# Softmax sums of an attention stage: from products with ones to ScalarE's accumulator

### What is the reference?

```python
x = x + xattn(layernorm(x), ctx, ctx)         # 25088 context rows, sigmoid scores: most of the time
x = x + attn(layernorm(x))                    # the stage that is changed: 256 tokens, 16 heads of 32
x = x + ffn(layernorm(x))                     # 8 experts, one for each token

# attn, with scores of 256 x 256 for each head, causal:
scores = where(causal, -inf, (q @ k.T + q_rope @ k_rope.T) / 8)
w = softmax(scores, axis=-1)
attn = einsum('bhqk,bkhd->bqhd', w, v).reshape(1, 256, 512)
return attn @ W_o
```

### What was edited?

The exponentials also write the sum of their row to a column of `esum` (16 heads, two halves of the queries). For each group, VectorE takes the reciprocal of 2 x 8 columns and copies each over 32 columns of `eexp`; four products of `eexp` with the identity transpose that into bank 7; ScalarE copies bank 7 to `rr`; VectorE multiplies `rr` with bank 6. The products with ones and the reciprocal of 128x512 are no longer there. The new part for a group is placed after the exponentials of its next-but-one step (the last group: after the loop's other work), and before the value products of the group's third step.

```diff
-        one_s = sb("one_s", [P, 32])
+        one_s = sb("one_s", [P, 1])
-        rs = sa("rs", [P, D])
+        esum = sa("esum", [P, 2, 16])
+        einv = sa("einv", [P, 2, 16])
+        eexp = sa("eexp", [P, 2, 8, 32])
+        rr = sa("rr", [P, D])
 ...
-                EX[p, u] = put("scalar", lambda e, c=c: e.activation(
+                h = heads[u + 2 * c]
+                EX[p, u] = put("scalar", lambda e, c=c, h=h: e.activation(
                     w[:, n * c:n * c + n], sbank(p, u)[:, n * c:n * c + n], ACT.Exp,
-                    bias=sm_s[:, k, 4 + c:5 + c], scale=0.125), ...
+                    bias=sm_s[:, k, 4 + c:5 + c], scale=0.125, accum_out=esum[:, qt, h:h + 1]), ...
 ...
         def a_pv(p):
-            for bk in (6, 7):
-                        lhs = v_s[:, kt, 32 * h:32 * h + 32] if bk == 6 else one_s[:]
+                    o = bank(6)[d:d + 32, T * (t % 2) + qt * P:T * (t % 2) + qt * P + P]
+                        o, v_s[:, kt, 32 * h:32 * h + 32], wT[2 * (p % 2) + u][:, c * P:c * P + P],
 ...
+        def a_rep(g):
+            hs = slice(8 * g, 8 * g + 8)
+            m = put("vector", lambda e: e.reciprocal(einv[:, :, hs], esum[:, :, hs]), [EX[3 * g + k, u] for k in range(3)
+                                                                                      for u in range(2)], "rc")
+            m = put("vector", lambda e: e.tensor_copy(
+                eexp[:], einv[:, :, hs].rearrange("p q (h o) -> p q h o", o=1).to_broadcast([P, 2, 8, 32])), [m], "rc")
+            for t in range(2):
+                for qt in range(2):
+                    f = put("tensor", lambda e, t=t, qt=qt: e.matmul(
+                        bank(7)[:, T * t + P * qt:T * t + P * qt + P],
+                        eexp[:, qt, 4 * t:4 * t + 4, :].rearrange("p h o -> p (h o)"), id_s[:],
+                        start=(t, qt) == (0, 0), stop=(t, qt) == (1, 1)), [m, VE] + ([RR[g - 1]] if g else []),
+                        "rr" if (t, qt) == (1, 1) else None)
+            RR[g] = put("scalar", lambda e: e.activation(rr[:], bank(7), ACT.Copy), [f] + ([AE[g - 1]] if g else []), "rr_s")
+
         def a_norm(g):
-            m = put("vector", lambda e: e.reciprocal(rs[:], bank(7)), [PV[3 * g + 2]], "rc")
             AE[g] = put("vector", lambda e: e.tensor_tensor(
-                aT[:, 2 * g:2 * g + 2, :], bank(6).rearrange("p (t n) -> p t n", t=2),
-                rs[:].rearrange("p (t n) -> p t n", t=2), ALU.mult), [m], "ae")
+                aT[:, 2 * g:2 * g + 2, :].rearrange("p t n -> p (t n)"), bank(6), rr[:], ALU.mult),
+                [RR[g], PV[3 * g + 2]], "ae")
 ...
             if p >= 2:
+                if p % 3 == 1:
+                    a_rep((p - 2) // 3)
                 a_pv(p - 2)
                 if p % 3 == 1:
                     a_norm((p - 2) // 3)
```

### What does the profiler show before the change?

The page is one execution under the profiler, slowest core; times in us unless marked ns, Lnnn a source line. Parts: engine busy times, 40 slices in busy tenths (PEclk is TensorE's granted clock), DMA queues, the critical chain, the costliest instruction groups (busy, mean ns, idle before and its releaser), DMA issues.

```text
span 607.1 us, 7646 instructions
## 1 busy us (share of the span) xinstructions
PE 580.2 (96%) x3086; PEld 482.3 (79%) x3086; DVE 455.6 (75%) x416; ACT 374.5 (62%) x401; POOL 2.0 (0%) x8
## 2 busy tenths in 40 slices
PE   7999999999999999999999999999999979956897
PEld 4788888888888888888888888888888838642896
DVE  4877878778787777878777787877878778776443
ACT  5775766767667676766767676676756545751221
POOL 1000000000000000000000000000000000000000
PEclk8999999999999999999999999999999998998799
DMA  8686775877657465565646556465563700000000
GB/s 334 248 311 253 279 262 208 345 268 293 242 202 283 170 253 208 208 243 181 267 179 238 218 199 258 167 269 191 225 225 122 274 4 2 1 1 0 1 1 35
DMA packets 17971, 116.36 MB, mean 192 GB/s; under 512 B 2256, under 2 KB 2704, under 8 KB 4624
## 3 DMA queue, kind: packets, MB, share of 16 engines
q1 hardware_dynamic: 17360, 115.29, 50.3%
q10 hardware_dynamic: 576, 0.59, 0.3%
HBM read 115.35 MB, written 0.52 MB: 191 GB/s over the span
## 4 chain that ended last, share of the span: by engine, by line
PE 92%; DVE 5%; ACT 1%; DMA 1%; issue 1%; DVEq 0%
PE ps L380 44%; PE ps L332 22%; PE ps L349 12%; PE ps L694 4%; PE ps L510 2%; PE ps L719 2%; PE ps L493 1%; DVE rs L642 1%; PE ps L671 1%; DMA x_s<-in_x 1%; PE ps L584 1%; PE ps L636 1%; ACT w L607 1%; PE ps L613 1%; DVE sm_s L599 0%
## 5 line engine op out<-in xcount | busy, mean ns | idle before, releaser
L380 PE MATMUL ps<-nl,zh 128*128 128x512 f32 x392 | 144.7, 389 | 0.2 <-DVE nl L404 0.2
L380 PE MATMUL ps<-nh,zh 128*128 128x512 f32 x392 | 144.7, 390 | 0.1
L380 PE MATMUL ps<-nh,zl 128*128 128x512 f32 x392 | 144.6, 389 | 0.0
L318 DVE TENSOR_TENSOR nl<-rawn,nh 128x2048 fp32r<-128x2048 f32 x48 | 110.0, 2293 | 27.3 <-issue 27.3
L359 ACT ACTIVATE zf<-ps 128x512 f32<-128x512 f32 x98 | 58.7, 599 | 94.8 <-PE ps L349 88.9
L364 DVE TENSOR_TENSOR zl<-zf,zh 128x1024 fp32r<-128x1024 f32 x49 | 60.1, 1226 | 73.0 <-ACT zh L363 73.0
L255 DVE TENSOR_TENSOR tl<-rawt,th 128x2048 fp32r<-128x2048 f32 x47 | 107.4, 2286 | 0.0
L316 ACT ACTIVATE nh<-rawn 128x2048 fp32r<-128x2048 f32 x48 | 91.6, 1908 | 0.0
L253 ACT ACTIVATE th<-rawt 128x2048 fp32r<-128x2048 f32 x47 | 89.6, 1906 | 0.0
L380 PEld LDWEIGHTS ps<-nl,zh 128*128 128x128 f32 x392 | 73.5, 188 | 15.8 <-DVE nl L404 0.6
L380 PEld LDWEIGHTS ps<-nh,zh 128*128 128x128 f32 x392 | 73.5, 188 | 15.7 <-issue 0.5
(11 more groups left out here) (164 smaller groups left out, 626.3 us busy)
## 6 DMA issues: line engine op xcount, KB each, us to landing
rawn<-in_ctxn SPq DMA_DIRECT2D x49, 1024.0 KB, 4.8
rawt<-in_ctxt SPq DMA_DIRECT2D x48, 1024.0 KB, 5.7
wd_s<-in_wd SPq DMA_DIRECT2D x2, 1024.0 KB, 8.3
wu_s<-in_wu SPq DMA_DIRECT2D x1, 2048.0 KB, 7.7
wg_s<-in_wg SPq DMA_DIRECT2D x1, 2048.0 KB, 7.5
rawt<-in_ctxt SPq DMA_DIRECT2D x2, 512.0 KB, 6.3
wv_s<-in_wvt SPq DMA_DIRECT2D x1, 1024.0 KB, 7.6
wq_s<-in_wq SPq DMA_DIRECT2D x1, 1024.0 KB, 8.0
```

What stands on the lines that cost most here:

```text
L318: Nl[b] = put("vector", lambda e: e.tensor_tensor(nl[b % 2][:], rawn[b % 2][:], nh[b % 2][:], ALU.subtract), [n_ld[b], Nh[b]] + [AV[k] for ...
L380: AV[b] = put("tensor", lambda e, z=z, n=n, i=i, j=j, r=r: e.matmul(bank(4 + r), z[:, j * T + r * P:j * T + r * P + P], n[:, j * D:(j + 1) ...
```

### What were the times without the change?

| What | Value |
|---|---|
| Median of three runs | 607.85 us |
| The profiled execution's own time | 608.87 us |
| Its span | 607.1 us |
| Mean granted clock of TensorE | 0.983 |
| TensorE matmul busy | 580.2 us (96%) |
| VectorE busy | 455.6 us (75%) |
| ScalarE busy | 374.5 us (62%) |

### What happened to the run time?

Run time stayed within half a per cent, down by 0.34%.

The changed kernel took 604.52 us (median of 20 runs, 602.99 to 608.04) against 606.96 us (median of 20 runs, 606.39 to 608.84) for the kernel before on the same chips: a ratio of 0.9966, 95% interval 0.9951 to 0.9980.

A forecast was written before the change was run, and what follows sets the result against it. The prediction took the attention stage's serial chain as the limit, with TensorE setting the pace between its ends. Gains of 3.4 us against costs of 3.7 us came out near zero: 607.7 us, range 605.4 to 610.0.

The forecast's parts named there:

- the layernorm and experts behind the stage only shift: After the attention stage: the code there only moves in time, so the sum has no gain or cost for it.
- the accumulator: Attention stage exponentials: each sum costs an estimated 0.2 us (0.1 overlap lost, plus a short read); costs total 3.7 us.
- side branch: Attention stage: if each exponential's sum costs 0.1 us or less, the gain mostly stays, near 605.5 us.
- the gain at the end: Last group, from last transpose to multiply: 5.4 us become 3.0 us, a gain of 2.4 us.
- the middle: First group's reciprocal, on the chain ahead of the next maxima: of 3.3 us only 1.0 comes back.
- the products would stand ahead of the scores: Middle of the stage: the multiply waits for products placed ahead of the next scores, part of why only 1.0 us returns.
- ScalarE's copy would be held up by four exponentials: Middle of the stage: the multiply waits for this copy, queued behind four exponentials, part of why only 1.0 us returns.
- The sum for the stage: Whole attention stage: gains of 3.4 us against costs of 3.7 us, net near zero.

### Why the prediction missed: it saw the chain of the stage, not the clock of the products behind it

The forecast was 607.7 us, range 605.4 to 610.0; the kernel took 604.52 us against 606.96 us before, 2.4 us less. The main cause of the measured outcome is TensorE's clock. The removed reciprocal of 128x512 had left TensorE idle for 4.2 us just ahead of the output projection, and the projection then ran at a mean clock of 0.68 to 0.71 and took 5.2 to 5.4 us. With the change it takes 3.74 us at 1.00: 1.5 to 1.7 us gained in code that the diff does not touch. Shown in both directions: four useless products in the kernel before, during that reciprocal, bring the projection to 3.74 us and the kernel from 607.50 to 605.13 us with the stage unchanged; a useless reciprocal in the changed kernel brings back 5.44 us and a kernel of 610.13 us, 2.6 us slower than the kernel before where the change is 2.4 faster; of these 5.1 us the reciprocal's own path is 3.4 and the projection 1.7. The attention stage itself (from its first scores to the projection) became only 0.95 to 0.97 us shorter. The page "TensorE: Matmul & The Clock Gate" of the Trainium skill says in Part 1 that a gate passes either half or all of the clock's pulses, depending on how busy the engine has been; the traces agree: inside the slow projection the granted clock is 0.50 from 548.0 to 551.0 us and 1.00 from 551.5 us.

Point by point:

- **Failed: "the layernorm and experts behind the stage only shift", with no term for the projection.** The forecast's sum ended at the multiply and took the projection behind it as unchanged. The kernel before had the sign in plain view: a projection of eight records in 5.41 us on its chain, at a granted clock of 0.68, behind 4.2 us without one product. This term alone is 1.5 to 1.7 of the 2.4 us.
- **Mis-sized: the accumulator, 0.2 us for each exponential and 3.7 us in all.** Its read lasts 0.23 us but overlaps its neighbours, so an exponential grew by 0.07 to 0.08 us. On the chain the sums cost 1.75 us, seen with the accumulator output taken away where the clocks were equal. The forecast had added loss of overlap and length of the read as if neither hid. Its side branch, 0.1 us or less for each and 605.5 us, had the price right, but it came near the measured time by luck: it let the stage gain over 2 us, and the stage gained under 1.
- **Right in size: the gain at the end, forecast 2.4 us.** It was 2.14 (6.81 us from the last transposes to the projection, then 4.67). The products with the identity (1.16 us, not 0.9) took the difference.
- **Failed: the middle, where 1.0 us of the first reciprocal's 3.3 was to come back.** Almost nothing did: from the start of the reciprocal to the last step's maxima the kernel took 3.99 us before and 3.94 after. VectorE's 3.3 us had hidden the next scores on TensorE; now the new products, the value products and those scores follow one another there. That the products would stand ahead of the scores was right. That ScalarE's copy would be held up by four exponentials was not: they had ended by 532.13 us, and the copy started at 533.33, when the products were done. What the stage did gain ahead of its end came from the products with ones that are gone: without the sums the small reciprocal starts 14.17 us after the first scores, the large one before started at 14.91 (a step's value products take 0.57 us of the chain, with the ones it was 1.01). With the 0.05 us of the middle that is 0.8 us, but the sums cost 1.0 us by then, and the last maxima start 0.2 us later than before (19.13 and 18.90 us). With the old way kept for the first group of heads they start at 18.89 us. Another 0.2 us were lost in the last step, where ScalarE's evacuation, waiting for transposes that now come later, stands ahead of the exponentials.
- **The sum for the stage.** Forecast 3.4 gained, 3.7 lost. Measured: about 2.9 gained (2.14 and 0.8), 2.0 lost (1.75 and 0.2), so 0.95 to 0.97 us less.

What stays open: how often a low stretch falls on the new products. It did in two of the five profiles of kernels that have them, in the one without sums and in the one with the change for the second group of heads alone, and then cost 1.5 to 1.8 us inside the stage. The changed kernel's runs spread over 5 us, those of the kernel before over 2.5, and the time of the changed kernel goes with the mean granted clock: 603.0 to 603.7 us at 0.991, 607.1 to 608.0 at 0.982 or 0.983. Where the time at the lower clock lies in the longer runs is not shown, as both profiles of the changed kernel are of runs at 0.991. That the projection keeps its 3.74 us in all runs is not shown either.

### What carries over to other kernels?

Price TensorE's work behind a serial stretch at the clock that it has now and at the clock that it would have: compare the time of the same products elsewhere, and read the granted clock of that stretch. When a serial step on another engine is shortened, look for what it was hiding (here the next scores), and for what its length did to the products behind it. A small extra instruction in a pipelined queue is priced by how much the busy time of the whole batch grows, not by its own duration.

### What did the runs show of the hardware?

- Useless work made the kernel faster: four f32 products of 128x512 in otherwise idle time, ratio 0.9963.
- A reciprocal of 128x512 from PSUM took 3.35 us on VectorE, a copy or multiply of the same size 0.69 us; a reciprocal of 128x16 took 0.24 us.
- The accumulator output appears as a record of its own, 0.19 to 0.29 us long, and adds 0.07 to 0.08 us to an exponential in a row of them.
- Low stretches of the clock also came behind shorter gaps than the 4.2 us ahead of the projection: without the sums, a gap of 2.0 us stood ahead of products at a clock of 0.61, while the changed kernel had a gap of 2.0 us in the same place and stayed at 1.00. So the last gap's length alone did not decide it.
